# Five edits to the order of work in an attention and expert kernel: copies, conversions, row loads, and where the third stream of tiles starts

### What is the reference?

```python
# x: (2, 8192, 1024); layer norm without weights
scores = einsum('bsd,de,bte->bst', ln(x), qk, ln(x)) / 32      # causal
x = x + einsum('bst,btd,de->bse', softmax(scores), ln(x), ov)
h = ln(x)
# gate: softmax over 16 experts, best 2 of 4 groups (by maximum), best 4 experts
a = silu(einsum('td,edi->tei', h, w1)) * einsum('td,edi->tei', h, w3)   # i = 512
y = einsum('tei,eid,te->td', a, w2, c)      # c: gate weights, zero for the others
z = silu(h @ ws1) * (h @ ws3) @ ws2         # shared expert, width 1024
out = x + y + z
```

### What does the change do?

It does five things. The first transpose of a "qp" unit is copied out by VectorE and not by ScalarE. Panel 4's keys (loads 40 to 47) are spread over panel 5's six units as 2, 2, 2, 1, 1, 0, where they were 0, 0, 3, 3, 2, 0. Five conversions are issued during the projection units 4, 6, 8, 10 and 11; the later ones follow at the same rate up to step 56, and the last five at one a step, where ten were spread over 15 steps. The third stream of tiles starts at tile 54 and not 53, and its first tile is the fifth in the order, no longer the third. At the start of the tiles the gathers are issued as weights and rows of the first two streams, then both weights of the third.

```diff
--- before.py
+++ after.py
@@ -23,7 +23,7 @@
 NT = NSLOT * 128
 WROW = 12288
 NTILE = 79
-STREAM0 = (0, 27, 53)
+STREAM0 = (0, 27, 54)
 NSTREAM = 3
 NSTEP = 72
 P0 = 56
@@ -107,7 +107,7 @@
             out.append((kind, i))
         out.extend(e for e in extra if e[0] == "xh")
         if ntr[0] < n_tr:
-            tr(False)
+            tr(kind == "qp")
         if kind == "qp":
             out.append(("qp_rest", i))
         pv = pend_pv.pop(0) if pend_pv else None
@@ -153,7 +153,7 @@
     s7, s6, s5, s4 = st[7], st[6], st[5], st[4]
     done = phase(qp[0:12] + s7, 22)
     done = phase(s6[0:3] + qp[12:13] + s6[3:4] + qp[13:16], 12)
-    done = phase(s5, 8, 2)
+    done = phase(s5, 8)
     done = phase(s4, 8, 2)
     for p in (3, 2, 1):
         done = phase(st[p], 8, 2)
@@ -178,6 +178,12 @@
 
 
 STEPS, TR_BY_VECTOR = schedule()
+
+
+STREAM = ([0, 1, 0, 1, 2] + 25 * [0, 1, 2])[:NTILE]
+NTH = [STREAM[:q].count(STREAM[q]) for q in range(NTILE)]
+NEXT = [next((k for k in range(q + 1, NTILE) if STREAM[k] == STREAM[q]), None)
+        for q in range(NTILE)]
 
 
 def counts(*kinds):
@@ -553,9 +559,13 @@
 
             nconv = 0
             for kind, i in STEPS:
-                if kind == "qk":
-
-                    due = i * 38 // P0 if i <= P0 else 38 + (i - P0) * 10 // 15
+                if kind == "qp" and j_qp(i) in (4, 6, 8, 10, 11):
+                    g.wait_ge(s_qp, j_qp(i))
+                    convert(nconv)
+                    nconv += 1
+                elif kind == "qk":
+
+                    due = 5 + i * 38 // P0 if i <= P0 else min(3 * NEXP, 43 + i - P0)
                     ov, sw = (i - 20) // 4, i - P0 - 2
                     if nconv < due or 20 <= i < 52 and i % 4 == 0 or sw >= 0:
                         g.wait_ge(s_qk, i + 1)
@@ -1204,7 +1214,7 @@
         CBUF = [OVB[:, :].bitcast(F32)[:, i * D:(i + 1) * D] for i in range(4)]
 
         def tile_of(q):
-            return STREAM0[q % 3] + q // 3
+            return STREAM0[STREAM[q]] + NTH[q]
 
         def half(buf, q):
             return lane2(buf, q, 512)
@@ -1227,46 +1237,47 @@
             def up(q):
                 j = tile_of(q)
                 g.indirect_dma_start(
-                    out=WUP[q % 3], out_offset=None, in_=wup_d,
+                    out=WUP[STREAM[q]], out_offset=None, in_=wup_d,
                     in_offset=bass.IndirectOffsetOnAxis(ap=WIDX[:, j:j + 1], axis=0),
-                    bounds_check=last_row, oob_is_err=False).then_inc(s_w13[q % 3], 16)
+                    bounds_check=last_row, oob_is_err=False).then_inc(s_w13[STREAM[q]], 16)
 
             def down(q):
                 j = tile_of(q)
                 g.indirect_dma_start(
-                    out=WDN[q % 3], out_offset=None, in_=wdn_d,
+                    out=WDN[STREAM[q]], out_offset=None, in_=wdn_d,
                     in_offset=bass.IndirectOffsetOnAxis(ap=WIDX[:, j:j + 1], axis=0),
-                    bounds_check=last_row, oob_is_err=False).then_inc(s_w2[q % 3], 16)
+                    bounds_check=last_row, oob_is_err=False).then_inc(s_w2[STREAM[q]], 16)
 
             last_row = g.to_reg(NEXP * 128 - 1)
             g.wait_ge(s_wcv, 16 * 3 * NEXP)
             g.wait_ge(s_place, 1)
             rows(0)
-            rows(1)
             g.wait_ge(s_place, 2)
             g.wait_ge(s_tok, 1)
             up(0)
+            rows(1)
+            down(0)
             up(1)
-            down(0)
             rows(2)
-            up(2)
             down(1)
+            third = STREAM.index(2)
+            up(third)
+            down(third)
             for i in range(2, 4):
                 add_shared(g, i)
             for q in range(NTILE):
                 if q == 0:
                     g.wait_ge(s_xt, 1)
                     rows(3)
-                if q + 3 < NTILE:
+                if NEXT[q] is not None:
                     g.wait_ge(s_h, 2 * (q + 1))
-                    up(q + 3)
+                    up(NEXT[q])
                 if q + 4 < NTILE:
                     g.wait_ge(s_xt, q + 2)
                     rows(q + 4)
-                if q + 2 < NTILE:
-                    if q >= 1:
-                        g.wait_ge(s_y, q)
-                    down(q + 2)
+                if q >= 1 and NEXT[q - 1] is not None:
+                    g.wait_ge(s_y, q)
+                    down(NEXT[q - 1])
             for i in range(2):
                 g.wait_ge(s_ys[i], 16 * ((NTILE + 1 - i) // 2))
             for i in range(4 * NSLOT):
...
     def up(q):                            # TensorE
         t.wait_ge(s_xte, q + 1)
-        t.wait_ge(s_w13[q % 3], 16 * (q // 3 + 1))
+        t.wait_ge(s_w13[STREAM[q]], 16 * (NTH[q] + 1))
...
     def down(q):
         t.wait_ge(s_ate, q + 1)
-        t.wait_ge(s_w2[q % 3], 16 * (q // 3 + 1))
+        t.wait_ge(s_w2[STREAM[q]], 16 * (NTH[q] + 1))
...
```

More of the change, by code:

```diff
@@ L1308, in up @@
                     t.wait_ge(s_shc, NEARLY)
-                wup = WUP[q % 3]
+                wup = WUP[STREAM[q]]
                 for which in range(2):
@@ L1325, in down @@
                     t.wait_ge(s_zc, 4)
-                wdn = WDN[q % 3]
+                wdn = WDN[STREAM[q]]
                 for ich in range(4):
```

### Where does the old version spend its time?

The page is one execution under the profiler, slowest core; times in us unless marked ns, Lnnn a source line. Parts: engine busy times, 40 slices in busy tenths (PEclk is TensorE's granted clock), DMA queues, the critical chain, the costliest instruction groups (busy, mean ns, idle before and its releaser), DMA issues.

```text
span 1594.7 us, 25401 instructions; the slowest of 8 cores (1550.0 to 1594.7 us)
## 1 busy us (share of the span) xinstructions
PE 1399.9 (88%) x8207; PEld 697.8 (44%) x8207; DVE 728.6 (46%) x1271; ACT 673.5 (42%) x1062; POOL 375.8 (24%) x407
## 2 busy tenths in 40 slices
PE   3778879999999999998877669999898999996995
PEld 2334434444454544544443334445454555442442
DVE  5536445454554544664556612222232223225678
ACT  5977555455464644545343323333333333330110
POOL 0000000000000001100002424445344445427451
PEclk9999978888999999999997989999999999998998
DMA  9547678989999999999920497765857484749997
GB/s 242 162 121 140 109 152 132 165 131 147 131 124 141 137 109 132 184 190 178 192 97 28 112 299 231 269 224 170 306 192 284 139 287 143 284 131 330 328 323 259
DMA packets 86079, 297.23 MB, mean 186 GB/s; under 512 B 25856, under 2 KB 26112, under 8 KB 75200
## 3 DMA queue, kind: packets, MB, share of 16 engines
q0 software_dynamic: 51248, 174.05, 54.2%
q1 hardware_dynamic: 34704, 121.56, 22.8%
HBM read 483.89 MB, written 114.82 MB: 375 GB/s over the span
## 4 chain that ended last, share of the span: by engine, by line
PE 59%; DMA 25%; issue 5%; DVE 5%; ACT 4%; POOL 1%; another core or an unknown queue 1%; SPq 0%; DVEq 0%; ACTq 0%; POOLq 0%
PE PS_PV L915 13%; PE PS_SE L1312 7%; PE PS_PV L1329 7%; DMA out<-OVB 7%; PE PS_SO L1312 7%; PE PS_SO L889 6%; PE PS_SE L889 6%; DMA x_d<-ACC 6%; PE PS_T L838 3%; DMA Q<-wdn_d,WIDX 2%; DMA OVB<-wup_d,WIDX 2%; PE PS_SE L932 2%; DMA PTS<-xrow_d,TOKI 2%; DMA KV<-wdn_d,WIDX 2%; PE PS_T L902 2%
## 5 line engine op out<-in xcount | busy, mean ns | idle before, releaser
L915 PE MATMUL PS_PV<-KV,PTS 128*128 128x512 bf16 x608 | 146.8, 397 | 0.0
L794 ACT COPY PTS<-PS_T 128x1024 bf16<-128x1024 bf16 (+1 forms) x88 | 85.6, 973 | 115.1 <-PE PS_T L902 115.1
L667 DVE SCALAR_TENSOR_TENSOR ACC<-ACC,SM,PS_PV 128x1024 f32<-128x1024 f32 x56 | 71.7, 1280 | 122.7 <-PE PS_PV L915 122.6
L552 POOL DMA_DIRECT2D wup_d<-w_img x32 | 16.7, 523 | 467.4 <-PE PS_SO L889 334.1
L1390 ACT COPY PBF<-PS_T 128x1024 bf16<-128x1024 bf16 x79 | 80.0, 1013 | 104.2 <-PE PS_T L1286 102.4
L915 PE MATMUL PS_PV<-VP,PTS 128*128 128x512 bf16 x480 | 118.9, 404 | 0.0
L1437 DVE COPY Q<-PS_PV 128x512 f32<-128x512 f32 x79 | 54.7, 692 | 128.7 <-PE PS_PV L1329 108.6
L1329 PE MATMUL PS_PV<-KV,STG 128*128 128x512 bf16 x424 | 100.1, 379 | 3.9 <-DMA KV<-wdn_d,WIDX 2.5
L1425 DVE TENSOR_TENSOR STG<-STG,PS_SE 128x512 bf16<-128x512 f32 x40 | 27.5, 688 | 151.1 <-PE PS_SE L1312 122.0
L889 PE MATMUL PS_SO<-KV,Q 128*128 128x512 bf16 x400 | 93.4, 387 | 0.0
L1398 ACT ACTIVATE STG<-PS_SE 128x512 f32<-128x512 f32 x52 | 31.1, 598 | 145.2 <-PE PS_SE L1312 88.1
(11 more groups left out here) (220 smaller groups left out, 2722.3 us busy)
## 6 DMA issues: line engine op xcount, KB each, us to landing
y_d<-Q SPq DMA_DIRECT2D x79, 512.0 KB
wup_d<-w_img POOLq DMA_DIRECT2D x32, 1024.0 KB, 17.9
STG<-x_seq SPq DMA_DIRECT2D x33, 512.0 KB, 12.8
wdn_d<-w_img POOLq DMA_DIRECT2D x16, 1024.0 KB, 16.2
ACC<-x_seq SPq DMA_DIRECT2D x31, 512.0 KB, 7.8
ACC<-x_own SPq DMA_DIRECT2D x23, 512.0 KB, 16.7
x_d<-ACC SPq DMA_DIRECT2D x16, 512.0 KB, 17.7
OVB<-x_d SPq DMA_DIRECT2D x16, 512.0 KB
```

The costliest lines, as they stand in the source:

```text
L667: v.scalar_tensor_tensor(acc(m), acc(m), smc(C_ALPHA + N_RS[i] % 3), PS_PV[:, :], ALU.mult, ALU.add).then_inc(s_acc, 1)
L794: s.copy(pts(kind, i)[:, 0:w], PS_PT[:, 0:w]).then_inc(s_pts, 1)
L915: op = t.matmul(PS_PV[:, half * 512:(half + 1) * 512], src[:, kt * 128:(kt + 1) * 128], vslice(p, kt, half * 512, 512), start=(kt == 0), s ...
```

### What were the times without the change?

| what | value |
|---|---|
| times of three runs | 1583.63, 1580.81, 1733.07 us |
| profiled execution | 1596.23 us, span 1594.7 us (core 5; the cores span 1550.0 to 1594.7) |
| 40 to 60 us, core 5 | PE 14.28 us, DVE 11.70, ACT 18.33; DMA share 0.57 |
| 60 to 80 us | PE 14.47, DVE 11.73, ACT 18.34; DMA share 0.54 |
| 80 to 100 us | PE 14.98, DVE 10.01, ACT 16.76; DMA share 0.48 |
| 200 to 240 us | PE 29.48, ACT 22.13; granted clock 0.78; DMA share 0.76 |
| 500 to 600 us | PE 99.14; 11 conversions issued; DMA share 0.98 |
| 700 to 760 us | PE 51.71; DMA share 0.99 |
| 760 to 840 us | PE 32.30 and 29.09 of 40; DMA share 0.89, then 0.31 |
| 900 to 960 us | PE 12.13, 13.39 and 14.34 of 20; DMA 242, 306, 313 GB/s |
| 1000 to 1400 us | PE 94 to 98% busy |
| waits of TensorE for weight gathers after 970 us, core 5 | 18.3 us in all |

### What did the forecast say?

Three stretches were said to decide, with ScalarE bounding the query projections, TensorE waiting at panel 5 and the first tiles, and the DMA full in the last panel. 4 + 11 + 4 + 2 = 21 us off 1584 gave 1563 us, range 1545 to 1582.

### Did it help?

Run time went down by 0.72%.

The changed kernel takes 1572.73 us (median; 1571.9 to 1703.06, 7 runs) against 1583.63 before (1580.28 to 1733.07, 7 runs). The ratio is 0.9928, with a 95% interval of 0.9903 to 0.9954: 11 us were gained where 21 were forecast. The medians hold disturbed runs too, in which the cores of one die run longer at a lower clock; the ratios, and the single times given for experiments that have no ratio, leave them out, but the profiles of the kernels with the copies alone and with the third stream later were taken in such runs.

A forecast was written before the change was run, and what follows sets the result against it.

The forecast's parts named there:

- Panel 5: Start of panel 5: spreading loads removes TensorE's 4.33 and 6.49 us waits, about 9 us, plus clock; 11 us gained.
- Projections: Query projections, 40 to 100 us: VectorE taking ScalarE's copy saves up to 10.7 us; with conversions filling the DMA, 4 counted.
- the way to a slower kernel: Conversions starve row loads, 60 to 115 us: eight units about 2 us longer, tile 3's rows 4 us later; 1604 us.
- Last panel: Last panel, DMA full until 760 us, ACC stores on the chain of waits: five conversions fewer return about 4 us.
- Tiles: Expert tiles: first seven gain nothing, tile 3's wait stays; fewer, no longer coinciding reloads trim later weight waits by 2 us.

The follow-up runs named there:

- third stream later: Against the changed kernel, the third stream's first gathers (3 MB) issued behind tile 2's gathers and tile 3's and 4's rows; ratio to the kernel before 0.9895.

### Why was the prediction right in direction and too large?

**The main cause.** The change is 11 us faster (ratio 0.9928) because panel 4's key rows are consumed from the first unit of panel 5. That edit alone gave a ratio of 0.9906; it shortened panel 5 from 57.0 to 45.1 us and panels 4 to 1 from 330.6 to 328.9 (medians of the cores). The other four edits together added nothing that can be measured: the interval of the keys alone (0.9878 to 0.9934) and that of the whole change (0.9903 to 0.9954) overlap.

**Panel 5: right in size, incomplete in its reason.** I forecast 11 us, about 9 from TensorE's waits and a few from its clock; the change took 11.6. On core 5 it was 12.1: 8.7 of idle time, and 3.4 since the same matmuls kept TensorE busy for 40.1 us in place of 43.5, at a granted clock of 0.92 over the panel in place of 0.85. I had blamed the bunching of eight loads into three units. With two loads a unit, but from the second unit on, the panel still took 52.7 us at the median. Each of the five buffers holds one load, so the sixth row load is issued only when the first buffer is consumed: on core 5, 15.8 us into the panel before, 11.4 from the second unit, 7.2 from the first. And I had left out what runs beside these loads. Before, they were issued behind two 1 MB conversions and took 15.7 to 20.1 us to land; from the first unit on they were issued ahead of them and took 4.3 to 10.1. In the kernel that loads them from the second unit on, whose cores all issued the sixth load at 11.4 us, the panel took 44.2 us on the one core where the sixth to eighth loads landed in a median of 12.9, and 50.8 to 57.8 on the seven where they took 19.4 to 21.3. So the landing counts beside the time of issue; how much of the gain is the earlier issue and how much the place ahead of the conversions stays open, since no run moved the one without the other.

**Projections: the sign was wrong.** I forecast 4 us of gain, and 4.4 were lost. Two terms were mis-sized. First, handing ScalarE's copy to VectorE was priced at the copy's 0.89 us for each of twelve units, up to 10.7; by itself it gave 4.7 us, since the period fell from 6.51 only to 6.1 to 6.3, where ScalarE begins to wait for TensorE. Second, the five conversions in this stretch: my 4 us of net gain allowed them at most 6.7 of the 10.7, and they cost 8.7 (first score matmul at 108.7 us with them, at 100.0 without). With the copy's real gain of 4.7 that is a loss. The contention was the one that I had named as the way to a slower kernel, but with half the cost: the 8.7 us are about 1 us for each of eight units and not 2, and on core 5 they did not fall evenly but mostly in one unit of 16 us. The row loads came late (VectorE waited 6.79 us for one, and ScalarE 6.24 for its statistics), with the DMA share at 1.01 and the clock at 0.74 in 80 to 100 us. The cost isn't the same on every core: in the changed kernel core 1 reached its first score matmul at 99.2 us, the others at 107.0 to 112.4.

The Trainium skill, in "DMA: Bandwidth & Descriptors", section "Queues, rings and completion order", says that each engine of the DMA takes turns between the queues it has work for. By that rule row loads in one queue and conversions in another would share the engines, and the trace agrees: in 50 to 100 us of the changed kernel (core 5) the queue of the row loads had 50.0% of the engines' time and that of the conversions 48.5%, and row loads into ACC, which landed in a median of 7.8 us over the kernel before, took 20.0.

**Last panel: about right, and part of an exchange.** I forecast 4 us. From the kernel before to the changed one it is 2.0, but single executions of the same code differ by up to 4.6 us there. All the kernels together say more: the five with the old schedule of conversions took 244.6 to 249.2 us (middle 247.4), the three with the new one 237.9 to 242.6 (middle 242.3), so about 5 us less, and the stores of ACC landed in 4.4 to 5.3 us in place of 17.7 to 21.0. In the pair that differs in the conversions alone the stage fell by 7.0. So the conversions cost 8.7 us early and return 5 to 7 late; moving them was an exchange and no gain.

**Tiles: wrong in what waits.** I forecast that the first seven tiles gain nothing and the later ones 2 us. The first seven lost: 63.5 us against 57.7, and 64.4 with the tile edits alone. I had looked at the rows of tile 3, and missed that tile 2 now uses a buffer of the first stream again and must wait for a weight gather of its own, which stands in the queue behind the third stream's 3 MB. It waited 15.52 us, though such a gather moves nothing where the expert is the same as before. (No row shows the bytes of one transfer, but this queue moved 171 MB in all, the conversions included, where 79 tiles of 3 MB each would be 237.) With these 3 MB moved behind that gather, tile 2 started 10 us sooner, but tile 3's gather stood behind them instead, for 11.38 us, and tile 7 came only 2 us sooner. The later tiles took 3.9 us less in the changed kernel, and 2.9 us more with the tile edits alone, where the same code differs by up to 7.0. The waits that I wanted to trim tell the same: TensorE's waits for weight gathers behind tile 7 came to 18.3 us on core 5 before, 18.9 in the changed kernel and 17.7 with the tile edits alone. So nothing is shown of the gain that I expected from reloads that no longer coincide. Tile 0 starts 2 to 3 us sooner after the shared output.

The sum: I forecast 4 + 11 + 4 + 2 = 21 us. By the medians it came to -4.4 for the projections, 13.3 for panels 5 to 1, 2.0 for the last panel, and 2.8 - 5.8 + 3.9 for the tiles; that is 11.8. That it comes so close to the measured 11 is partly luck, since the rows of the last panel and of the later tiles are uncertain by 4.6 and 7.0 us. What remains open: how much of the later tiles is the change at all; how much of panel 5 is the earlier issue of the loads and how much their place ahead of the conversions; why panels 4 to 1 lost 1.7 us; and whether the conversions could be placed where neither stage pays.

### What carries over to other kernels?

When a stage waits for late loads, look not only at how many loads fall into each unit, but at when the first buffer is released, since the next load can't be issued before, and at which large transfers are issued ahead of it (here the loads took a median of 19.0 us to land behind two conversions and 6.9 ahead of them). A DMA share of 0.5 is not free room beside a stage whose loads have little slack; price the moved transfers against the loads they will share the engines with, and count what the old place gives back. In one queue, give every gather its place by the order in which results are needed, those too that may move nothing: here tile 2 started 32.7 us after tile 0 with 3 MB ahead of its gather, and 22.5 with them behind.

### What did the runs show of the hardware?

Stages in which TensorE waited also showed a lower granted clock. In 80 to 100 us, where it was held up for late rows, the granted clock was 0.74 in the changed kernel, and 0.75 with only the copies given to VectorE and the conversions rescheduled, but 1.00 with the copies alone. In 200 to 240 us, in panel 5, it rose from 0.78 to 0.98 once most of the waiting was gone, and over the panel the same work then took 3.4 us less of TensorE's busy time. The Trainium skill, in "TensorE: Matmul & The Clock Gate", section "Part 1: The HAM clock gate", says that the half-rate state is the default and that activity releases it; the trace agrees: in the changed kernel the sixteen matmuls right behind the 15.52 us of idle time at tile 2 took 5.47 us, where later groups of sixteen took 3.62.

Conversions of 1 MB from f32 to bf16 within device memory slowed the row loads beside them. With five of them added in the projections, the 512 KB loads into ACC landed in a median of 20.0 us in place of 3.6 (core 5, 50 to 100 us). In panel 5, loads issued behind two conversions landed in 15.7 to 20.1 us, and loads issued ahead of them in 4.3 to 10.1.

A single core of a single execution can mislead. On core 0 the tiles took 13 us longer in the changed kernel than before (510.6 against 497.7 us from the first to the last), while the median of all cores was unchanged (490.4 and 490.3). That looks like a price of the new streams, but in the kernel with only the copies given to VectorE, whose tile code is the old one, core 0 took 510.2.
